# A transformer-like stack on one core: layer 2 spread over other expert pairs and four PSUM banks, with norm steps split in the tail

### What does this kernel compute?

```python
x = L0_attn_x                                    # [4, 512, 128] float32
x = layernorm(x + attention0(x))                 # 16 heads of 8, rotary, softmax
x = layernorm(x + experts(x))                    # 16 experts, 4 chosen, plus a shared one
x = layernorm(x + linear_attention(x))
x = layernorm(x + lora_experts(x))

def linear_attention(x):                         # layer 2, first half
    q, k, v = x @ Wq + bq, x @ Wk + bk, x @ Wv + bv        # split in 16 heads of 8
    q_, k_ = (elu(heads @ random_matrix) + 1) / 16         # 32 features a head
    kv, k_sum = k_.T @ v, k_.sum(tokens)
    return (q_ @ kv / max(q_ @ k_sum, 1e-6)) @ Wo + bo

def lora_experts(x):                             # layer 2, second half
    gate = top 2 of softmax(x @ R.T) among 8, made to sum to 1
    return x @ W.T + b + sum over experts e of gate[e] * (x @ A[e].T) @ B[e].T
```

### What was edited?

It moves V, K, Q, KT, O, AT, Y1 and norm2 to other places beside the pairs (O of a chunk over two pairs, K and Q two at a time), so that O of chunk 2 is issued in the tail. The gate product of all pairs uses bank 0 alone, and bank 1 joins 6, 7 and 4 in the rotation of layer 2. In the tail a norm is two entries: "root" (GpSimd's part) and "scale" (VectorE's part). The order of the tail, its banks and the counts of warming products are new, and ScalarE takes the reading of qp of the last chunk from VectorE.

```diff
--- before.py
+++ after.py
@@ -33,7 +33,7 @@
 
 CW = 3
 EARLY_BASE = 2
-WARM = {("x2T", 3): 6, ("x3T", 3): 5, ("ghT", 3): 5}
+WARM = {("x2T", 3): 2, ("x3T", 3): 8, ("ghT", 3): 8}
 
 
 EARLY = dict(w_kq=4 * D, b_rope=4, cos=T, sin=T, w_v=D, ident=P, bv_row=D)
@@ -216,24 +216,26 @@
                                (13, "gate", 3, 0), (20, "combine", 3, 0)):
             beside[at].append((kind, b, i))
 
-        steps = ((0, "chunk", 0), (1, "norm1", 0), (3, "x2T", 0), (4, "kp", 0), (4, "qp", 0), (4, "V", 0), (5, "K", 0),
-                 (5, "K", 1), (5, "K", 2), (5, "K", 3), (6, "Q", 0), (6, "Q", 1), (6, "Q", 2), (6, "Q", 3), (7, "KV", 0),
-                 (8, "KT", 0), (8, "O", 0), (8, "O", 1), (9, "AT", 0), (10, "Y1", 0), (11, "norm2", 0),
-                 (13, "x3T", 0), (14, "lg", 0), (14, "la", 0), (16, "ghT", 0), (17, "Y2", 0), (17, "norm3", 0))
+        steps = ((0, "chunk", 0), (1, "norm1", 0), (3, "x2T", 0), (4, "kp", 0), (4, "qp", 0), (5, "K", 0),
+                 (5, "K", 1), (4, "V", 0), (6, "K", 2), (6, "K", 3), (7, "Q", 0), (7, "Q", 1), (7, "KV", 0), (8, "Q", 2),
+                 (8, "Q", 3), (8, "KT", 0), (9, "O", 0), (10, "O", 1), (11, "AT", 0), (12, "Y1", 0), (12, "norm2", 0),
+                 (13, "x3T", 0), (14, "lg", 0), (14, "la", 0), (16, "ghT", 0), (17, "Y2", 0), (18, "norm3", 0))
         for n in reversed(range(NB)):
             for at, kind, c in steps:
                 beside[PAIRS * (n + 1) + at].append((kind, n, c))
         del beside[NB * PAIRS:]
-        layer2 = [("chunk", 3, 0), ("flush", 3, 0), ("one", 3, 0), ("AT", 2, 0), ("Y1", 2, 0), ("norm1", 3, 0), ("x2T", 3, 0),
-                  ("kp", 3, 0), ("qp", 3, 0), ("V", 3, 0), ("norm2", 2, 0), ("K", 3, 0), ("K", 3, 2),
-                  ("one", 3, 1), ("Q", 3, 0), ("Q", 3, 2), ("KV", 3, 0), ("x3T", 2, 0), ("KT", 3, 0), ("lg", 2, 0),
-                  ("O", 3, 0), ("O", 3, 1), ("la", 2, 0), ("AT", 3, 0), ("advance", 2, 30), ("Y1", 3, 0), ("flush", 3, 1),
-                  ("base", 2, 0), ("norm2", 3, 0), ("ghT", 2, 0), ("x3T", 3, 0), ("Y2", 2, 0), ("lg", 3, 0), ("la", 3, 0),
-                  ("base", 3, 0), ("norm3", 2, 0), ("ghT", 3, 0), ("Y2", 3, 0), ("flush", 3, 2), ("norm3", 3, 0)]
-        tail_bank = {("AT", 2): 6, ("Y1", 2): 4, ("x2T", 3): 7, ("kp", 3): 6, ("qp", 3): 4, ("V", 3): 7,
-                     ("KV", 3): 2, ("x3T", 2): 3, ("KT", 3): 0, ("lg", 2): 1, ("la", 2): 2, ("O", 3): 4, ("ghT", 2): 3,
-                     ("AT", 3): 6, ("Y1", 3): 7, ("base", 2): 0, ("x3T", 3): 6, ("lg", 3): 4, ("la", 3): 5, ("base", 3): 1,
-                     ("ghT", 3): 3}
+        layer2 = [("chunk", 3, 0), ("root", 3, 1), ("flush", 3, 0), ("O", 2, 0), ("scale", 3, 1), ("flush", 3, 1), ("O", 2, 1),
+                  ("one", 3, 0), ("root", 1, 3), ("scale", 1, 3), ("x2T", 3, 0), ("AT", 2, 0), ("kp", 3, 0), ("Y1", 2, 0),
+                  ("flush", 2, 0), ("root", 2, 2), ("K", 3, 0), ("qp", 3, 0), ("K", 3, 2), ("V", 3, 0), ("one", 3, 1), ("Q", 3, 0),
+                  ("Q", 3, 2), ("KV", 3, 0), ("KT", 3, 0), ("scale", 2, 2), ("flush", 2, 1), ("O", 3, 0), ("O", 3, 1),
+                  ("x3T", 2, 0), ("AT", 3, 0), ("lg", 2, 0), ("Y1", 3, 0), ("root", 3, 2), ("flush", 3, 2), ("la", 2, 0),
+                  ("base", 2, 0), ("advance", 2, 4), ("scale", 3, 2), ("x3T", 3, 0), ("ghT", 2, 0), ("lg", 3, 0), ("la", 3, 0),
+                  ("base", 3, 0), ("advance", 3, 40), ("Y2", 2, 0), ("flush", 2, 2), ("root", 2, 3), ("ghT", 3, 0),
+                  ("Y2", 3, 0), ("flush", 3, 3), ("root", 3, 3), ("scale", 2, 3), ("scale", 3, 3)]
+        tail_bank = {("O", 2): 6, ("x2T", 3): 4, ("AT", 2): 5, ("kp", 3): 6, ("Y1", 2): 7, ("qp", 3): 4, ("V", 3): 5,
+                     ("KV", 3): 4, ("KT", 3): 5, ("O", 3): 0, ("x3T", 2): 4, ("lg", 2): 5, ("la", 2): 6, ("AT", 3): 7,
+                     ("Y1", 3): 2, ("ghT", 2): 3, ("x3T", 3): 4, ("base", 2): 5, ("lg", 3): 6, ("la", 3): 7, ("base", 3): 0,
+                     ("ghT", 3): 1}
         crowded = {s for one in beside for s in one}
 
         uses = [[] for _ in range(8)]
@@ -242,18 +244,18 @@
         for s in ropes:
             uses[s[2]].append(s)
         for i in range(NB * PAIRS):
-            uses[i % 2].append(("gate_e", i, 0))
+            uses[0].append(("gate_e", i, 0))
             uses[2 + i % 2].append(("up_e", i, 0))
         for b in range(NB):
             uses[5].append(("y_e", b, 0))
-        rotating = ("kp", "qp", "K", "Q", "V", "KV", "KT", "O", "AT", "Y1", "x3T", "lg", "ghT", "Y2")
+        rotating = ("kp", "qp", "K", "Q", "V", "KV", "KT", "O", "AT", "Y1", "x3T", "lg", "la", "ghT", "Y2")
         swap = 0
         for one in beside + [layer2]:
             for kind, b, c in one:
                 if (kind, b, c) not in crowded:
                     if kind == "one":
                         for i in range(4):
-                            uses[(2, 3, 0, 1, 4, 5, 6, 7)[4 * c + i]].append(("KQ"[c], b, i))
+                            uses[(2, 3, 0, 1, 6, 7, 2, 3)[4 * c + i]].append(("KQ"[c], b, i))
                     elif kind == "base":
                         uses[tail_bank[kind, b]].append(("Y2", b, 0))
                     elif kind not in ("K", "Q", "Y2") and (kind, b) in tail_bank:
@@ -261,16 +263,12 @@
                     continue
                 if kind in in_misc:
                     bank = MISC
-                elif kind == "la":
-                    bank = 7
                 elif kind not in rotating:
                     continue
                 else:
 
-                    swap = (swap + 1) % 3
-                    bank = (6, 7, 4)[swap]
-                    if kind == "lg":
-                        bank, swap = 6, 1
+                    swap = (swap + 1) % 4
+                    bank = (6, 7, 4, 1)[swap]
                 uses[bank].append((kind, b, c))
         turn = {u: (bank, n) for bank in range(8) for n, u in enumerate(uses[bank])}
 
@@ -477,6 +475,8 @@
                     rest_split(a, m)
                 if kind == "dev" or kind == "norm" and a == last:
                     deviation(0, a)
+                if kind == "root":
+                    deviation(m, a)
                 if kind == "norm1":
                     deviation(1, a)
                 if kind == "norm2":
@@ -607,7 +607,7 @@
                 if kind in ("K", "Q") and m % 2:
                     return
                 if kind in ("norm", "norm1", "norm2", "norm3", "chunk", "load", "split", "store", "late", "res", "maxq", "dev", "flush",
-                            "advance"):
+                            "advance", "root", "scale"):
                     return
                 u = (kind, b, m)
                 o = bank_of(u)
@@ -910,7 +910,7 @@
                     if a:
                         wait_full(act, ("K", a - 1, 3))
                     fn(kT, bank_of(u)[:, :], ACT.Identity, bias=c_["bk_col"]).then_inc(kT_done, 1)
-                if kind == "qp" and a != last:
+                if kind == "qp":
                     wait_full(act, u)
                     if a:
                         wait_full(act, ("Q", a - 1, 3))
@@ -1200,14 +1200,11 @@
 
                     finish(kind in ("combine", "ghT"))
                 if kind[:4] == "norm":
-                    first = a == last and kind != "norm"
-                    urgent.insert(0 if first else len(urgent), normalise(int(kind[4:] or 0), a))
+                    urgent.append(normalise(int(kind[4:] or 0), a))
+                if kind == "scale":
+                    urgent.append(normalise(m, a))
                 if kind == "gate":
                     routing.append(route(a))
-                if kind == "qp" and a == last:
-                    wait_full(dve, u)
-                    wait_full(dve, ("Q", a - 1, 3))
-                    V.tensor_scalar(qT, bank_of(u)[:, :], c_["bq_col"], None, ALU.add).then_inc(qT_done, 1)
                 if kind == "flush":
                     finish()
                 if kind == "advance":
```

### What does the profiler show before the change?

One profiled execution on the slowest core, in us unless ns is written; L12 is line 12 of the kernel. 1 busy time (PEld: TensorE's weight loads), 2 busy tenths in 40 slices (PEclk: granted clock), 3 DMA queues, 4 the chain that ended last, 5 costly groups with the idle time before them and its releaser, 6 DMA issues. The chain is left out here.

```text
span 508.5 us, 8336 instructions
## 1 busy us (share of the span) xinstructions
PE 456.9 (90%) x3083; PEld 231.0 (45%) x3083; DVE 377.0 (74%) x1001; ACT 233.7 (46%) x323; POOL 104.6 (21%) x103
## 2 busy tenths in 40 slices
PE   8799989999999999998999899899889887987872
PEld 3332232333433343332445566456557555673761
DVE  6289897887889889879854988768756874754653
ACT  2404657667576665755684122632353234503310
POOL 9790073401571001000010002000200120012020
PEclk9979999999999999999999999989989997978896
DMA  5755342222232243310032213111301120000001
GB/s 153 241 149 187 95 123 102 95 72 68 49 119 95 71 116 106 109 29 1 23 85 43 83 62 104 42 43 43 82 23 43 41 84 1 1 21 1 2 0 41
DMA packets 24867, 36.19 MB, mean 71 GB/s; under 512 B 2678, under 2 KB 16246, under 8 KB 24822
## 3 DMA queue, kind: packets, MB, share of 16 engines
q1 hardware_dynamic: 24828, 35.67, 24.1%
HBM read 23.94 MB, written 11.53 MB: 70 GB/s over the span
## 5 line engine op out<-in xcount | busy, mean ns | idle before, releaser
L1156 DVE TENSOR_REDUCE negmax<-psum 128x1 f32<-128x512 f32 x256 | 170.2, 688 | 37.5 <-PE psum L541 37.4
L854 ACT ACTIVATE probs<-psum 128x1024 f32<-128x1024 f32 x128 | 127.6, 1022 | 60.0 <-PE psum L557 57.7
L541 PE MATMUL psum<-KS,QS 125*128 125x512 bf16 x256 | 100.1, 391 | 7.8 <-DVE negmax L1156 3.4
L576 PE MATMUL psum<-probs,VA 128*32 128x256 f32 x1024 | 80.5, 390 | 0.4 <-ACT probs L854 0.4
L557 PE MATMUL psum<-QS,KS 128*128 128x512 bf16 x256 | 76.0, 380 | 0.3
L833 PE MATMUL psum<-xT,late 128*128 128x512 f32 x144 | 72.1, 625 | 0.0
L465 POOL TENSOR_SCALAR var<-mv 128x4 f32<-128x4 f32 x16 | 3.6, 225 | 287.5 <-DVE mv L1063 287.4
L541 PEld LDWEIGHTS psum<-KS,QS 125*128 125x128 bf16 x256 | 24.9, 97 | 83.0 <-DVE negmax L1156 37.6
L986 ACT ACTIVATE QS<-psum 128x512 f32<-128x512 f32 x36 | 21.5, 598 | 60.3 <-PE psum L833 60.3
L820 PEld LDWEIGHTS psum<-late,QS 128*128 128x128 f32 x288 | 35.8, 192 | 18.5 <-DVE QS L1027 11.0
L820 PE MATMUL psum<-late,QS 128*128 128x128 f32 x288 | 39.7, 281 | 4.9 <-DVE QS L1027 3.1
(11 more groups left out here) (147 smaller groups left out, 552.5 us busy)
## 6 DMA issues: line engine op xcount, KB each, us to landing
stack_dram<-parts SPq DMA_DIRECT2D x24, 384.0 KB, 3.7
cw<-w_dram SPq DMA_DIRECT2D x32, 256.0 KB, 3.3
KS<-stack_dram SPq DMA_DIRECT2D x16, 288.0 KB
QS<-stack_dram SPq DMA_DIRECT2D x16, 288.0 KB
late<-in_late SPq DMA_DIRECT2D x6, 330.5 KB, 4.5
res<-in_x SPq DMA_DIRECT2D x4, 256.0 KB, 3.5
w_dram<-wT SPq DMA_DIRECT2D x4, 256.0 KB, 4.3
out_y<-KS SPq DMA_DIRECT2D x4, 256.0 KB, 2.3
```

Of the source, the lines that this page charges most:

```text
L541: mm(sm_bank(u)[:, :], QS[b % 2][0:KROW, h, qt * P:(qt + 1) * P], KS[b % 2][0:KROW, h, :], start=True, stop=True).then_inc(sm_full, 1)
L576: last_ = mm(ps[6][32 * j:32 * j + 32, q], VA[b % 2][:, kt, h, :], probs[:, n % 2, j, q], start=(kt == 0 and half == 0), stop=(kt == NT - ...
L854: fn(probs[:, n % 2, 2 * hf:2 * hf + 2, :], psum[:, 2 * hf:2 * hf + 2, :], ACT.Exp, scale=float(DH) ** -0.5).then_inc(exp_done, 1)
L1156: V.tensor_reduce(out=negmax[:, G % 4, i:i + 1], in_=sm_bank(u)[:, :], axis=X, op=ALU.max, negate=True).then_inc(sm_free, 1)
```

### What were the times without the change?

| what | value |
| --- | --- |
| device time, median of 3 | 509.97 us (508.72 to 512.26) |
| profiled execution, its own time | 510.35 us |
| its span | 508.5 us |
| mean granted TensorE clock | 0.954 |
| TensorE busy (PE) | 456.9 us, 90% |
| VectorE busy (DVE) | 377.0 us, 74% |
| ScalarE busy (ACT) | 233.7 us, 46% |
| GpSimd busy (POOL) | 104.6 us, 21% |
| PE busy in 380 to 410 us of the span | 27.26 of 30.00 us, clock 1.00 |
| PE busy in 440 to 460 us | 15.37 of 20.00 us, clock 0.83 |
| PE busy in 480 to 490 us | 7.65 of 10.00 us, clock 0.73 |
| PE busy in 490 to 500 us | 5.56 of 10.00 us, clock 0.95 |
| the 32 output products (O) of one chunk, at 388.62 us | 3.76 us |

### What was expected?

It took TensorE as the main stage's limit (zero gain there) and the tail as a chain of waiting engines: 4.4 + 1.5 + 3.4 - 0.5 = 8.8 us off 509.97, giving 501.2 us, range 495.5 to 507.5.

### Did it help?

The kernel now needs 5.7% less time.

The changed kernel took 481.79 us (median; 480.5 to 482.9) beside 510.99 us for the kernel before in the same session; the ratio is 0.9432, with a 95% interval of 0.9385 to 0.948. It is 29 us faster. In the profiled execution the span fell from 508.5 to 480.6 us.

The account below looks back on a forecast made before the run.

Parts of the forecast that it names:

- The main stage: zero, give or take 3 us: Main stage: TensorE is the limit and idles little, so later gate products against smoother exponentials sum to zero, ±3 us.
- The rival to the other side, stalls of the single gate bank: Expert pairs: one gate bank stalls most of 36, 0.4 us each, 14 us more, 515 us; slower by over 1%: 0.06.
- The filled gap at the tail's start, 4.4 us: Tail's start: chunk 2's output products fill the idle time before chunk 3's transpose; 4.4 us of filled idleness.
- Gate steps of chunk 2 behind the output readings, 1.5 us: Tail: chunk 2's gate steps move from between chunk 3's two output readings to behind them; 1.5 us saved.
- Chunk 3's gate steps first near the end, 3.4 us: Near the end: chunk 3's gate steps go ahead of chunk 2's statistics and scaling; 3.4 of 3.85 us saved.
- the two stores that fall together: Kernel's end: the two last stores now fall together, which costs 0.5 us.

### Why was the prediction wrong?

**The main cause of the outcome.** The change made the kernel 29 us faster (481.79 against 510.99 us). In the profiled executions the span fell by 27.9 us, and 23.9 us of it lie in the main stage of 36 expert pairs, from the first to the last down product: 176.3 us before, 152.4 after. There TensorE, which works through its list in order, almost never reaches a product whose operand or bank another engine has yet to finish. Two moves in the order do it together. The feature products K and Q of a chunk come two at a time instead of four, so that fewer of ScalarE's exponentials stand ahead of the next pair; and the output products O come one pair behind KT, from whose product VectorE makes their operand (AT and Y1, which use the result, move along, and O of chunk 2 falls into the tail). These moves alone, on the kernel before with its banks and its tail order, gave a main stage of 153.6 us and 490.97 us in all. With the bursts halved but O beside the same pair as KT the kernel took 511.67 us, no better than before, because TensorE then waited about 2.1 us ahead of O three times. With O later but the bursts of four back, the changed kernel took 490.38 us, 8.6 us more, and its main stage 159.9 us. In main-stage time, O later was worth 22.3 us where the bursts were halved (175.9 to 153.6 us, 3.8 us of it work that moved to the tail), while halving was worth 0.4 us without the later O (176.3 to 175.9) and 7.5 us with it and the new banks (159.9 to 152.4).

**"The main stage: zero, give or take 3 us" was the step that failed.** The forecast said that TensorE is the limit there and idles little, so that another pair for a product moves work and removes none. The rows said otherwise: in the main stage before, TensorE was busy 160.5 of 176.3 us, so 15.8 us were open, and its granted clock was 0.94, another 10.6 us. I had the list of TensorE's waits in hand (lg behind ScalarE's exponentials 3.7 us, down products behind VectorE 3.1 and 1.8, O behind VectorE 1.8, Q 1.7) and read it as small change, since 90% busy looks like a full engine. Measured, 9.5 us of standing and 10.6 us of clock went; the remaining 3.8 us are O of chunk 2, which moved to the tail.

**The clock was left out of the sum.** TensorE stood 2.39 us ahead of lg of chunk 1, and behind that wait gate and up products took 3.48 instead of 1.88 us at half clock. With the three longest waits for ScalarE filled by useless products the useful ones started no earlier, and still the kernel before took 506.60 instead of 509.46 us in that session (ratio 0.994, interval 0.990 to 0.998): the clock behind a wait has its own price. But the half clock came back at other places, and the clock of the main stage rose only from 0.94 to 0.96; it was 1.00 in every kernel that had both moves.

**The rival to the other side, stalls of the single gate bank, is real but small.** The forecast priced it at 14 us if the readers lag. In the changed kernel a gate product waited for that bank once, 1.4 us. Where the readers do lag it bites: 5.6 us in six waits with the new banks on the old order, and up to 3.18 us at once with the bursts of four back. With the old banks, two for the gate product and three in turn for layer 2, the changed kernel took 482.19 us, so the new banks neither cost nor bring anything measurable there.

**"The filled gap at the tail's start, 4.4 us": the size came near, the mechanism was wrong.** The forecast let O of chunk 2 fill the time in which TensorE waits for chunk 3's norm. From the last down product to chunk 3's transpose it was 7.8 us before and is 6.0 us now with O of chunk 2 inside. With the 3.8 us that O no longer takes in the main stage this is a gain of 5.6 us, where the forecast had 4.4. But with O of chunk 2 put at the head of the old tail it was 11.7 us: O was added nearly in full, and TensorE still stood 2.39 us. By the traces the gain comes from the new order of the norms, in which VectorE scales chunk 3 ahead of the other chunks; no run moved the norms alone. That the size came near is luck.

**"Gate steps of chunk 2 behind the output readings, 1.5 us" was too large.** Before, the last product of chunk 3's O ended at 478.30 and the output transpose began at 480.09 us, 1.8 us later, with gate steps in between; now it is 1.1 us (451.90 to 453.03), 0.7 us less.

**"Chunk 3's gate steps first near the end, 3.4 us" was too large.** From the start of lg of chunk 3 to the reading of its last product it took 11.2 us (490.04 to 501.23) and takes 9.4 us (463.92 to 473.33): 1.8 us less. Half of that is clock: the last output product took 2.08 us at half clock before and takes 1.16 now. The gate steps are ready 2.3 us earlier than TensorE takes them up (468.57 against 470.85), as the output product of chunk 2 and seven warming products stand ahead in TensorE's order. The end of one wait uncovered the next engine. The forecast's 0.5 us for the two stores that fall together isn't seen: from the last reading to the end it was 7.3 us and is 7.3 us.

**The term missing in the tail is O of chunk 3 at half clock.** It took 3.74 us before and 7.04 us in the changed kernel, 3.3 us more; with O of chunk 2 at the head of the old tail it took 6.30 us. So the rest shrank by only 1.1 us (1.8 us up to chunk 3's transpose, 2.5 us lost from there to lg of chunk 3, 1.8 us behind), where the forecast implies 5 us (8.8 less the 3.8 us of O, which it took out of the main stage). Against an old tail with the same work in it, behind the same main stage, the new order is worth more: 63.2 against 55.3 us, and 489.05 against 481.79 us for the kernels. Of these 7.9 us, 5.7 are gained by the time of chunk 3's transpose, none from there to lg of chunk 3, and 2.3 behind it.

**What stays open.** Why the half clock comes at one place and not at another is not settled: products behind 1.81 us of standing ran at full clock, and O of chunk 2 in the kernel before fell to half clock behind 0.62 us. O of chunk 3 ran at half clock in the changed kernel (7.04 us), O of chunk 2 did not (3.66). Whether the fourth bank or lg's free choice of bank ended lg's wait on the old order was not separated, nor the effect of the later AT and Y1 from that of O, and O later with bursts of four on the old banks was not run. Another 2.9 us of the change in span were there before 43 us of the span, in code that the change does not touch.

### What carries over to other kernels?

On an engine that works in order and is busy nine tenths of a stage, the missing tenth is what an order can win, so list its waits there and look at what the granted clock loses in the same stage. Put one stage of other work between a product and the engine that makes its operand or empties its bank, and cut bursts that a slower reader has to work off; check both, since halving the bursts alone only moved the wait to the next product. A new buffer helps only where the order still makes someone wait for it: undo parts one by one before the plainest part of a change gets the credit. Work moved into a gap is free only where the end of the gap doesn't move back with it, so look also at the engine that is waited for there.

### What did the runs show of the hardware?

TensorE's granted clock fell behind quite short waits in an otherwise busy stage: half clock followed 2.39 us of standing ahead of lg, 2.14 us ahead of O with the bursts halved, and only 0.62 us ahead of O of chunk 2 in the kernel before. The length of the single wait doesn't decide it: 1.81 us ahead of a down product were followed by full clock. Filling a wait of that size ahead of lg with ten bf16 products of 512 columns (2.33 us) kept the products behind it at full clock, but with three waits so filled another stretch lost it: O of chunk 0 took 5.02 instead of 3.76 us, and gate and up behind it 3.76 instead of 1.96. Warming by hand shifted a part of the loss here rather than removing it.

A run of 32 output products with 36 columns took 3.66 us at full and 7.04 us at half clock.
